# A fused alignment and expert kernel on one core: the squares of one load unit on ScalarE, square sums ahead of stores, the wave's first step between two stores, and the slot work moved

## The chip, the cores and the metric

The kernel runs on one core of a Trainium2 chip. Its time is the device time of one execution in microseconds (us). The kernel before takes 290.94 us, the median of three runs (290.82 to 291.04).

## What is computed

Four residual blocks are added to `x` (8 x 56 x 128), with a context `ctx` of 8 x 1500 x 128. Everything is float32. The change touches the first block and the preparation of the second:

```python
# block 1: dynamic time warping of the context onto the normalised tokens
D = sqrt(max(aa[:, None] + bb[None, :] - 2 * a @ b.T, 0))    # aa, bb: sums of squares of the rows
R[i, j] = D[i, j] + min(R[i-1, j], R[i, j-1], R[i-1, j-1])
# walk back from the last cell along the smallest neighbour; each token sums its context rows
x = x + tanh(g_xattn[0]) * aligned
# block 2: soft mixture of experts; its slot embeddings are normalised
se = slot_embeds / max(norm(slot_embeds), 1e-12) * sqrt(128) * gamma_slot    # 8 x 64 x 128
```

Here `a` is the context of one batch, `b` the normalised tokens. Blocks 3 (a linear attention part) and 4 (a mixture of experts, top 2 of 8) follow. Their work is not changed.

## The kernel before, in words

The program is one stream of instructions for each engine, ordered by hand, with semaphores between them. `wait_ge` blocks the whole engine behind it, and `then_inc` counts when an instruction is done. PE is TensorE, DVE is VectorE, ACT is ScalarE, POOL is GpSimd, SP issues the DMAs.

**Load phase (to about 44 us).** The context of a batch is cut into 15 lanes of 100 rows. A unit is five lanes of two batches (500 KB); there are 12 units, `u = 0..11` (`UN`), four for each third of the lanes. For each unit:

- SP loads it with four DMAs (L383). After unit 5 it issues the load of the slot embeddings (L387); the weights and small tensors follow behind all units.
- PE transposes it (`transpose_ctx`, L685), multiplies it with the tokens (`products`, L699) and turns the products back (`turned`, L710) into two PSUM banks, which are free once unit `u - 1` has been stored.
- ACT copies the transposed context (L513) and adds the tokens' square sums (`rows_out`, L524).
- POOL squares the unit's context (L466) into one of two halves of a buffer (`squares`), taken in turn by even and odd units. It waits until DVE has summed unit `u - 2`.
- DVE sums the squares (`add_squares`, L1116) and adds them while it stores the products in two parts (`store_products`, L1132) into `prod`, along diagonals. Its order is store `u - 2`, then sum `u`. Between the sum of unit 10 and store 9 it does `slot_scales` (L1140, L1141), for which ACT has squared the slot embeddings (L540, L543).

**The wave (44 to 106 us).** 70 steps of DVE (shuffle L1171, minimum L1174, scan L1179, difference L1163), each on one diagonal over 8 x 15 lanes. Each scan needs the one before and the distances of its step. The distances are made for a few steps at a time (`DSPANS`): PE transposes `prod` (L777) after all stores, ACT takes Relu and Sqrt (L554, L557). ACT and PE also make the direction weights `move_w` for the walk back (L563, L568, L574 on ACT; L749 to L767 on PE), some spans behind the wave. Between the distances of the first spans PE and ACT also prepare small weights (`weights_by_feature`) and the turned slot embeddings.

**The walk back (106 to 157 us).** 70 steps of DVE (L1193, L1194, L1200), which start when the last `move_w` is written. Then follow the masks, the aligned sums and blocks 2 to 4.

```python
            for u in range(UN + 2):
                if u >= 2:
                    store_products(u - 2)
                if u < UN:
                    add_squares(u)
                if u == 10:
                    slot_scales()
```

The copy into the first column of `move_w` (L1110) is done by DVE ahead of this loop.

## Time and profile before

| | us |
|---|---|
| median of three runs | 290.94 |
| the profiled execution | 291.17 |
| its span, first to last instruction | 289.2 |
| PE busy | 224.0 (77%) |
| DVE busy | 192.0 (66%) |
| ACT busy | 143.5 (50%) |
| POOL busy | 34.6 (12%) |

The shares are averages over the stages above, which have different limits. The views used further on are the chain of work that ended last; the timelines of single engines (start, duration, instruction, and in brackets the idle time before it with the engine that ended it); and windows of the span. Instructions of one engine overlap a little at their ends, so the time that one takes in a row of several is read from start to start. Of the page, the granted tensor clock in 40 slices is full but for the slice from 43 to 51 us and those from about 116 to 159 us.

### The profile page before, as it was taken

What the parts mean: (1) busy time and instruction counts of PE and PEld (TensorE: products, weight loads), DVE (VectorE), ACT (ScalarE), POOL (GpSimd) and SP (SyncE); (2) the same over time, 40 slices, a digit from 0 to 9 for tenths busy, and PEclk for the clock granted to TensorE, in tenths of its full rate; (3) what the DMA queues carried; (4) which work ended last, traced back from release to release, by engine and by line L of the source; (5) the groups of instructions that cost most, each with busy time, mean ns of one, the idle gap of its engine ahead of it and who ended that gap; (6) DMA issues with size and microseconds to landing.
All of it is one profiled execution on the core that took longest, in us unless ns stands there. A gap on an engine that the chain in (4) does not pass through costs nothing.

```text
span 289.2 us, 4063 instructions
## 1 busy us (share of the span) xinstructions
PE 224.0 (77%) x1230; PEld 135.5 (47%) x1230; DVE 192.0 (66%) x926; ACT 143.5 (50%) x299; POOL 34.6 (12%) x35
## 2 busy tenths in 40 slices
PE   7799989787786680000039999999999999999995
PEld 7555648444443240000029994533444795455554
DVE  7597887999999968888887977941121645221125
ACT  5677867575675370000041847785547164454330
POOL 7699840000001000000000000000000000000000
PEclk9999995999999997555559999999999999999999
DMA  6999808000000008000000000000000000430001
GB/s 142 222 214 222 211 10 275 15 3 0 0 1 1 0 3 290 0 1 0 1 0 0 3 2 0 0 2 0 0 0 3 0 2 1 121 137 0 0 0 34
DMA packets 19204, 13.86 MB, mean 48 GB/s; under 512 B 1893, under 2 KB 17006, under 8 KB 19182
## 3 DMA queue, kind: packets, MB, share of 16 engines
q1 hardware_dynamic: 19182, 13.60, 18.6%
q8 instruction: 10, 0.16, 0.2%
q14 instruction: 12, 0.10, 0.1%
HBM read 13.35 MB, written 0.24 MB: 47 GB/s over the span
## 4 chain that ended last, share of the span: by engine, by line
PE 50%; DVE 37%; SPq 6%; issue 4%; DMA 2%; ACT 1%; DVEq 0%
DVE region_w L1179 9%; PE ps L981 7%; PE ps L991 7%; DVE xsq_s L1200 6%; PE ps L870 5%; PE ps L881 5%; SPq L383 5%; DVE xsq_s L1194 4%; PE ps L801 4%; DVE xsq_s L1193 4%; DVE region_w L1171 3%; DVE region_x L1174 3%; DVE region_x L1163 2%; DMA ctx_n<-in_ctx_dram 2%; PE ps L699 2%
## 5 line engine op out<-in xcount | busy, mean ns | idle before, releaser
L790 PE MATMUL ps<-keys_x,ones 128*100 128x344 f32 x4 | 2.6, 802 | 41.3 <-ACT keys_x L587 41.3
L656 ACT ACTIVATE region_x<-ps,b_t 128x448 f32<-128x448 f32 x32 | 19.8, 633 | 21.5 <-PE ps L981 19.2
L466 POOL TENSOR_TENSOR region_x<-ctx_n 100x1280 f32<-100x1280 f32 x12 | 27.8, 2320 | 5.7 <-DVE bb_n L1107 3.7
L639 ACT ACTIVATE region_x<-ps,d_inv 128x512 f32<-128x512 f32 x32 | 19.3, 687 | 13.4 <-PE ps L870 13.4
L1179 DVE TENSOR_TENSOR_SCAN region_w<-region_x,region_w 128x100 f32<-128x100 f32 x50 | 21.3, 426 | 3.6 <-ACT region_w L557 1.3
L1321 DVE SCALAR_TENSOR_TENSOR region_d<-ps,b_t,region_d 128x448 f32<-128x448 f32 x7 | 4.7, 683 | 28.1 <-PE ps L991 22.5
L1200 DVE CUSTOM_DVE_ANT_0 xsq_s<-xsq_s,region_x 128x101 f32<-128x101 f32 x70 | 18.6, 265 | 5.9 <-ACT region_x L574 2.0
L981 PE MATMUL ps<-xt_s,region_x 128*128 128x448 f32 x56 | 22.3, 541 | 0.0
L991 PE MATMUL ps<-region_x,region_w 128*128 128x448 f32 x56 | 22.2, 539 | 0.0
L563 ACT ACTIVATE region_x<-region_x,tiny 128x500 bf16<-128x500 bf16 (+2 forms) x15 | 10.3, 684 | 22.3 <-DVE region_x L1163 22.3
L587 ACT ACTIVATE keys_x<-keys,lane_sel 128x43 f32<-128x43 f32 x8 | 1.9, 316 | 38.9 <-DVE keys L1200 38.9
L790 PEld LDWEIGHTS ps<-keys_x,ones 128*100 128x100 f32 x4 | 1.0, 277 | 42.0 <-issue 42.0
L1116 DVE TENSOR_REDUCE aa_n<-region_x 100x10 f32<-100x1280 f32 x12 | 17.8, 1480 | 3.7 <-POOL region_x L466 3.5
L1194 DVE TENSOR_SCALAR xsq_s<-key,keys 128x100 f32<-128x100 f32 x70 | 18.4, 263 | 0.0
L749 PE MATMUL ps<-region_x,neg_i 128*128 128x500 f32 (+2 forms) x22 | 11.4, 601 | 8.6 <-DVE region_w L1179 8.6
L668 PE MATMUL ps<-ident,ones 128*128 128x128 f32 x108 | 16.6, 313 | 1.7 <-POOL ident L435 1.7
L668 PEld LDWEIGHTS ps<-ident,ones 128*128 128x128 f32 x108 | 15.8, 229 | 2.5 <-POOL ident L435 1.7
L513 ACT ACTIVATE region_x<-ps 128x500 f32<-128x500 f32 x24 | 13.8, 583 | 6.3 <-PE ps L685 6.3
L1163 DVE TENSOR_TENSOR region_x<-region_w 128x100 bf16<-128x100 f32 x70 | 16.7, 238 | 0.0
L870 PE MATMUL ps<-region_x,region_d 56*128 56x512 f32 x64 | 16.2, 618 | 0.0
L881 PE MATMUL ps<-region_x,region_d 128*64 128x512 f32 x64 | 15.9, 606 | 0.0
L991 PEld LDWEIGHTS ps<-region_x,region_w 128*128 128x128 f32 x56 | 10.6, 190 | 10.4 <-issue 10.4
(194 smaller groups left out, 478.3 us busy)
## 6 DMA issues: line engine op xcount, KB each, us to landing
ctx_n<-in_ctx_dram SPq DMA_DIRECT2D x24, 240.0 KB
region_x<-in_L_ffn_W_dram SPq DMA_DIRECT2D x1, 2048.0 KB, 9.3
region_d<-wt_rows SPq DMA_DIRECT2D x8, 224.0 KB, 4.9
w_s<-in_L_ffn_w_dram SPq DMA_DIRECT2D x2, 256.0 KB, 4.3
ctx_n<-in_ctx_dram SPq DMA_DIRECT2D x24, 10.0 KB
se_n<-n_L_ffn_slot_embeds_dram SPq DMA_DIRECT2D x1, 256.0 KB, 6.0
x_s<-in_x_dram SPq DMA_DIRECT2D x2, 112.0 KB
out_dram<-x_s SPq DMA_DIRECT2D x4, 56.0 KB
```

The source lines that it names most:

```text
L466: g.tensor_tensor(squares[0:N, u % 2, :, :, :], rows, rows, ALU.mult).then_inc(sq_up, 1)
L639: a.activation(h_s[:, n % NHR, :], bank(H_BANKS[n % 4]), ACT.Gelu, scale=d_inv[:, k, 2 * t + h:2 * t + h + 1]).then_inc(h_up, 1)
L656: a.activation(tokens(ht_s[:, e % 2, q, :]), bank(hidden_bank(n))[:, 0:B * S].rearrange("p (b s) -> p b s", b=B), ACT.Gelu, bias=b1_t[:, n ...
L668: T.matmul(bank(free_bank)[:, 0:P], ones[:, :], ident[:, :], start=True, stop=True)
L870: T.matmul(bank(H_BANKS[n % 4]), disp_t[SP * h:SP * h + S, t, k * P:(k + 1) * P], xw_s[SP * h:SP * h + S, t, :], start=True, stop=True).th ...
L881: last = T.matmul(ps[SP * h:SP * h + SP, SUM_BANKS[t % 2], :], comb_t[:, k, at:at + SP], h_s[:, n % NHR, :], start=(k == 0), stop=(k == KS ...
L981: T.matmul(bank(hidden_bank(n))[:, 0:B * S], ew1_s[:, e, q * P:(q + 1) * P], tokens(xt_s[:, :]), start=True, stop=True).then_inc(eh_ps, 1)
L991: last = T.matmul(bank(4 + e % 2)[:, 0:B * S], ew2_s[:, e, q, :], tokens(ht_s[:, e % 2, q, :]), start=(q == 0), stop=(q == Q - 1))
L1163: v.tensor_tensor(side_r[:, ring(s), :], cost[:, s, 1:R], cost[:, s, 0:N], ALU.subtract).then_inc(gap_up, 1)
L1179: v.tensor_tensor_scan(cost[:, s + 1, 1:R], least(s, s + 1)[:, 0, :], cost[:, s + 1, 1:R], cost[:, s + 1, 0:1], ALU.min, ALU.add).then_inc ...
L1194: v.tensor_scalar(below[:, i % 2, 1:R], key4[:, :], keys[:, s + 1:s + 2], float(PATH), ALU.is_lt, ALU.mult).then_inc(below_up, 1)
L1200: v.tensor_tensor_reduce(hit[:, i % 2, :], below[:, i % 2, :], move_w[:, s, :], 1.0, 0.0, ALU.add, ALU.max, keys[:, s:s + 1]).then_inc(key ...
```

## The change

- **Slot load:** the DMA of the slot embeddings is issued behind all context loads, ahead of the weights.
- **Unit 6's squares:** POOL skips unit 6 (`SQ_SIDE`). ACT squares its two batches with two Square instructions behind `rows_out(5)`, into the same half of the buffer, once unit 4's sum is done.
- **Order on DVE:** from unit 8 on the sum of unit `u` comes ahead of store `u - 2`. The first step of the wave stands between stores 9 and 10. The copy into `move_w` stands behind store 11, since the squares' buffer now lies over `move_w`.
- **Early distances:** the spans of the distances are five steps each from step 0 on (14 in place of 15). PE transposes those of steps 0 to 4 in its turn of unit 7, those of steps 5 to 9 right behind the last turned products, both into bank 7; ACT takes Relu and Sqrt behind `rows_out(8)` and `rows_out(11)`. The lags of the direction weights are counted one lower, which keeps them where they were against the wave.
- **Banks:** the last unit's turned products go to banks 0 and 1 and don't wait for store 10.
- **Slot work:** ACT's squares and root stand in the wave behind `SLOTS_AT = 7`; DVE's scales between two instructions of the first step of the walk back; ACT's scaled copies, PE's transposes and the last copy behind the direction weights.

```diff
--- before.py
+++ after.py
@@ -62,12 +62,17 @@
...
-    DSPANS = [(0, 1), (1, DG)] + [(n, n + DG) for n in range(DG, STEPS, DG)]
+    DSPANS = [(n, n + DG) for n in range(0, STEPS, DG)]
+    EARLY = 2
+    EARLY_AT = 7
+    SQ_SIDE = 6
+    assert DG * EARLY <= 2 * TC and DG <= TC
     ND = len(DSPANS)
...
     SMALL_AT = 2
+    SLOTS_AT = 7
     EXIT = 16384.0
...
@@ -94,7 +99,7 @@
...
         region_x = sb("region_x", [P, B * L])
-        squares = region_x[:, 3536:3536 + 4 * TC * D].rearrange("p (r h c d) -> p r h c d", r=2, h=2, d=D)
+        squares = region_x[:, 0:4 * TC * D].rearrange("p (r h c d) -> p r h c d", r=2, h=2, d=D)
         ctx_t = region_x[:, 7072:7072 + RINGC * TN].rearrange("p (r n) -> p r n", n=TN)
...
@@ -304,6 +309,7 @@
...
         sq_up = sem("sq_up")
+        sq_side = sem("sq_side")
         under_up = sem("under_up")
...
@@ -352,10 +358,15 @@
...
-        CT_BANKS, PROD_BANKS, TURN_BANKS = (0, 1, 2), (3, 4), (5, 6)
+        CT_BANKS, PROD_BANKS = (0, 1, 2), (3, 4)
+        def turn_bank(u, k):
+            return k if u == UN - 1 else 5 + k
         SMALL_ALL = 16 * 9
         CONSTS = 6
-        SIGN_LAG, EXIT_LAG, WEIGH_LAG = 4, 5, 6
+        SIGN_LAG, EXIT_LAG, WEIGH_LAG = 3, 4, 5
         Z_BANKS, W_BANKS = (3, 4), (6, 7)
...
@@ -383,9 +394,8 @@
...
                           .then_inc(ctx_part[u], 16)
-                if u == 5:
-                    sp.dma_start(se_n[:, :, :], slot_embeds.rearrange("e t d -> (e t) d").rearrange("(k p) d -> p k d", p=P))\
-                       .then_inc(se_in, 16)
+            sp.dma_start(se_n[:, :, :], slot_embeds.rearrange("e t d -> (e t) d").rearrange("(k p) d -> p k d", p=P))\
+               .then_inc(se_in, 16)
             sp.dma_start(w1_s[:, :], w1).then_inc(w12_in, 16)
...
@@ -453,17 +463,21 @@
...
+            squared = 0
             for u in range(UN):
+                if u == SQ_SIDE:
+                    continue
                 t, q = unit(u)
...
                     pool.wait_ge(bb_up, TT)
-                if u >= 1:
-                    pool.wait_ge(sq_up, u)
+                if squared >= 1:
+                    pool.wait_ge(sq_up, squared)
                 if u >= 2:
...
                 g.tensor_tensor(squares[0:N, u % 2, :, :, :], rows, rows, ALU.mult).then_inc(sq_up, 1)
+                squared += 1
...
@@ -524,6 +538,23 @@
...
+            def distances(n, at):
+                act.wait_ge(dist_ps, n + 1)
+                s0, s1 = DSPANS[n]
+                rows = cost[:, 1 + s0:1 + s1, 1:R]
+                a.activation(rows, spread(at, s1 - s0), ACT.Relu).then_inc(relu_up, 1)
+                act.wait_ge(relu_up, n + 1)
+                a.activation(rows, rows, ACT.Sqrt).then_inc(dist_up, 1)
+            def squares_side(h):
+                t, q = unit(SQ_SIDE)
+                act.wait_ge(ctx_part[SQ_SIDE], 64)
+                act.wait_ge(aa_pool, SQ_SIDE - 1)
+                a.activation(squares[0:N, SQ_SIDE % 2, h, :, :], ctx_v[0:N, 2 * q + h, TC * t:TC * t + TC, :],
+                             ACT.Square).then_inc(sq_side, 1)
             for u in range(UN + 1):
...
@@ -533,28 +564,17 @@
...
                     rows_out(u - 1)
-                if u == 8:
-                    act.wait_ge(se_in, 16)
-                    for k in range(KS):
-                        a.activation(se_t[:, k * D:(k + 1) * D], se_n[:, k, :], ACT.Square,
-                                     accum_out=se_sq[:, k:k + 1]).then_inc(se_sum, 1)
-                    act.wait_ge(se_sum, KS)
-                    a.activation(se_r[:, :], se_sq[:, :], ACT.Sqrt, scale=1.0 / D).then_inc(se_root, 1)
-                if u == 11:
-                    act.wait_ge(se_inv, 1)
-                    for k in range(KS):
-                        a.activation(se_n[:, k, :], se_n[:, k, :], ACT.Copy, scale=se_r[:, k:k + 1]).then_inc(se_up, 1)
+                if u == SQ_SIDE:
+                    squares_side(0)
+                    squares_side(1)
+                if u == EARLY_AT + 2:
+                    distances(0, 7)
+                if u == UN:
+                    distances(1, 7)
             for n in range(WEIGH_LAG + NSP):
-                if n < ND:
-                    act.wait_ge(dist_ps, n + 1)
-                    s0, s1 = DSPANS[n]
-                    rows = cost[:, 1 + s0:1 + s1, 1:R]
-                    a.activation(rows, bank(n % 3)[:, 0:(s1 - s0) * N].rearrange("p (s n) -> p s n", n=N),
-                                 ACT.Relu).then_inc(relu_up, 1)
-                    act.wait_ge(relu_up, n + 1)
-                    a.activation(rows, rows, ACT.Sqrt).then_inc(dist_up, 1)
+                if EARLY <= n < ND:
+                    distances(n, n % 3)
                 if 0 <= n - SIGN_LAG < NSP:
...
@@ -571,6 +591,8 @@
...
                     act.wait_ge(weigh_ps, m + 1)
+                    if m == 0:
+                        act.wait_ge(aa_pool, UN)
                     a.activation(move_w[:, s0:s1, 1:R], spread(W_BANKS[m % 2], s1 - s0),
...
@@ -578,9 +600,20 @@
...
                     a.activation(b12_t[:, :], bank(7)[:, 2 * D:2 * D + E * Q + E], ACT.Copy).then_inc(small_up, 1)
-                    act.wait_ge(small_ps, 2)
-                    a.activation(se_t[:, :], bank(5), ACT.Copy, scale=gam_s[:, 0:1]).then_inc(small_up, 1)
+                if n == SLOTS_AT:
+                    act.wait_ge(se_in, 16)
+                    for k in range(KS):
+                        a.activation(se_t[:, k * D:(k + 1) * D], se_n[:, k, :], ACT.Square,
+                                     accum_out=se_sq[:, k:k + 1]).then_inc(se_sum, 1)
+                    act.wait_ge(se_sum, KS)
+                    a.activation(se_r[:, :], se_sq[:, :], ACT.Sqrt, scale=1.0 / D).then_inc(se_root, 1)
+            act.wait_ge(se_inv, 1)
+            for k in range(KS):
+                a.activation(se_n[:, k, :], se_n[:, k, :], ACT.Copy, scale=se_r[:, k:k + 1]).then_inc(se_up, 1)
+            act.wait_ge(small_ps, 2)
+            a.activation(se_t[:, :], bank(5), ACT.Copy, scale=gam_s[:, 0:1]).then_inc(small_up, 1)
...
@@ -704,25 +737,38 @@
...
                 for k, (c0, c1) in enumerate(TURNED):
-                    if u >= 1:
+                    if 1 <= u < UN - 1:
                         pe.wait_ge(prod_up, 2 * (u - 1) + k + 1)
                     for c in range(c0, c1):
-                        last = T.transpose(bank(TURN_BANKS[k])[0:N, (c - c0) * TP:(c - c0 + 1) * TP],
+                        last = T.transpose(bank(turn_bank(u, k))[0:N, (c - c0) * TP:(c - c0 + 1) * TP],
                                            rows_s[0:TP, u % 2, c * N:(c + 1) * N], ident[0:TP, 0:TP])
...
                 pe.wait_ge(small_in, SMALL_ALL)
+                pe.wait_ge(relu_up, EARLY)
                 for h in range(2):
...
                 T.transpose(bank(7)[:, 2 * D + E * Q:2 * D + E * Q + E], b2_s[:, :], ident[0:E, 0:E]).then_inc(small_ps, 1)
+            def slots_by_feature():
                 pe.wait_ge(se_up, KS)
...
                 last.then_inc(small_ps, 1)
+            def step_rows(n, at):
+                s0, s1 = DSPANS[n]
+                pe.wait_ge(prod_up, min(2 * UN, 2 * PAIRS * (n + 1)))
+                for s in range(s0, s1):
+                    last = T.transpose(bank(at)[:, (s - s0) * N:(s - s0 + 1) * N], prod[0:N, :, s],
+                                       ident[0:N, 0:N])
+                last.then_inc(dist_ps, 1)
...
@@ -736,6 +782,11 @@
...
                     turned(u - 2)
+                if u == EARLY_AT:
+                    step_rows(0, 7)
+                if u == UN + 1:
+                    pe.wait_ge(relu_up, 1)
+                    step_rows(1, 7)
...
@@ -757,7 +808,7 @@
...
                 if m == 0:
-                    pe.wait_ge(small_up, 3)
+                    pe.wait_ge(small_up, 2)
                 if m >= 2:
...
@@ -769,14 +820,10 @@
...
             for n in range(WEIGH_LAG + NSP):
-                if n < ND:
-                    if n >= 3:
+                if EARLY <= n < ND:
+                    if n >= EARLY + 3:
                         pe.wait_ge(relu_up, n - 2)
-                    s0, s1 = DSPANS[n]
-                    for s in range(s0, s1):
-                        last = T.transpose(bank(n % 3)[:, (s - s0) * N:(s - s0 + 1) * N], prod[0:N, :, s],
-                                           ident[0:N, 0:N])
-                    last.then_inc(dist_ps, 1)
+                    step_rows(n, n % 3)
                 if n == SMALL_AT:
...
@@ -784,6 +831,7 @@
...
+            slots_by_feature()
             pe.wait_ge(relu_up, ND)
...
@@ -1107,18 +1155,19 @@
...
-            v.tensor_copy(move_w[:, :, 0:1], hop[:, None, 0:1].to_broadcast([P, STEPS, 1])).then_inc(own_side, 1)
             def add_squares(u):
                 t, q = unit(u)
-                dve.wait_ge(sq_up, u + 1)
+                if u == SQ_SIDE:
+                    dve.wait_ge(sq_side, 2)
+                else:
+                    dve.wait_ge(sq_up, u + 1 if u < SQ_SIDE else u)
                 v.tensor_reduce(aa_v[0:N, 2 * q:2 * q + 2, 1 + TC * t:1 + TC * t + TC], squares[0:N, u % 2, :, :, :],
...
-            def by_batch(k, count):
-                base = bank(TURN_BANKS[k])[0:N, 0:1]
+            def by_batch(u, k, count):
+                base = bank(turn_bank(u, k))[0:N, 0:1]
                 return bass.AP(tensor=base.tensor, offset=base.offset,
...
@@ -1130,7 +1179,7 @@
...
                     v.tensor_tensor(diagonal(q, TC * t + c0, TC * t + c1),
-                                    by_batch(k, c1 - c0),
+                                    by_batch(u, k, c1 - c0),
                                     aa_v[0:N, 2 * q:2 * q + 2, at:at + c1 - c0, None].to_broadcast([N, 2, c1 - c0, S]),
...
@@ -1140,16 +1189,6 @@
...
-            dve.wait_ge(dve_c, done[0])
-            dve.wait_ge(pads, 3)
-            for u in range(UN + 2):
-                if u >= 2:
-                    store_products(u - 2)
-                if u < UN:
-                    add_squares(u)
-                if u == 10:
-                    slot_scales()
             from_above = [i if i % LPB == 0 else i - 1 for i in range(32)]
...
@@ -1163,8 +1202,8 @@
...
-            dve.wait_ge(prod_ps, UN)
-            for s in range(STEPS):
+            def wave_step(s):
                 if s >= 1:
...
@@ -1180,6 +1219,21 @@
...
                 side(s)
+            dve.wait_ge(dve_c, done[0])
+            dve.wait_ge(pads, 3)
+            for u in range(UN + 2):
+                if SQ_SIDE + 2 <= u < UN:
+                    add_squares(u)
+                if u >= 2:
+                    store_products(u - 2)
+                if u < SQ_SIDE + 2:
+                    add_squares(u)
+                if u == UN - 1:
+                    wave_step(0)
+            v.tensor_copy(move_w[:, :, 0:1], hop[:, None, 0:1].to_broadcast([P, STEPS, 1])).then_inc(own_side, 1)
+            for s in range(1, STEPS):
+                wave_step(s)
             dve.wait_ge(exit_ps, (STEPS - 2 * DG) // DG)
@@ -1193,6 +1247,8 @@
...
                                 ALU.is_lt, ALU.mult).then_inc(below_up, 1)
+                if i == 0:
+                    slot_scales()
                 for n in range(NSP):
...
```

## Rows read from the trace of the kernel before

**Rows 1.** The chain that ended last, in order of time: start, us, what.
```profile
43.92 1.14 PE ps L777 x5
...
47.05 0.43 DVE region_w L1179
```

**Rows 2.** Timeline of DVE: start, us, instruction, idle before and its releaser.
```profile
9.55 0.32 DVE L1110 CAST region_x<-hop 128x70 f16<-128x70 f32 x1
...
23.69 0.80 DVE L1132 TENSOR_TENSOR region_d<-ps,aa_n 100x336 f32<-100x336 f32 x2 [0.24 <-PE ps L710]
24.41 1.49 DVE L1116 TENSOR_REDUCE aa_n<-region_x 100x10 f32<-100x1280 f32 x1
...
30.69 1.48 DVE L1116 TENSOR_REDUCE aa_n<-region_x 100x10 f32<-100x1280 f32 x1
...
39.15 0.43 DVE L1140 TENSOR_SCALAR se_r<-se_r 128x4 f32<-128x4 f32 x1
...
40.42 1.48 DVE L1116 TENSOR_REDUCE aa_n<-region_x 100x10 f32<-100x1280 f32 x1
41.82 0.79 DVE L1132 TENSOR_TENSOR region_d<-ps,aa_n 100x336 f32<-100x336 f32 x2
43.06 0.81 DVE L1132 TENSOR_TENSOR region_d<-ps,aa_n 100x336 f32<-100x336 f32 x2 [0.44 <-PE ps L710]
...
45.02 0.43 DVE L1179 TENSOR_TENSOR_SCAN region_w<-region_x,region_w 128x100 f32<-128x100 f32 x1 [0.91 <-ACT region_w L557]
...
46.19 0.42 DVE L1179 TENSOR_TENSOR_SCAN region_w<-region_x,region_w 128x100 f32<-128x100 f32 x1 [0.35 <-ACT region_w L557]
```

**Rows 3.** Timeline of POOL, its 12 squares.
```profile
9.79 21.95 POOL L466 TENSOR_TENSOR region_x<-ctx_n 100x1280 f32<-100x1280 f32 x9 [3.73 <-DVE bb_n L1107]
32.34 7.23 POOL L466 TENSOR_TENSOR region_x<-ctx_n 100x1280 f32<-100x1280 f32 x3 [0.60 <-DVE aa_n L1116]
```

**Rows 4.** Timeline of PE in the load phase (units 2, 3, 6, 8 and 11).
```profile
13.16 1.08 PE L685 MATMUL ps<-ident,ctx_n 100*128 100x100 f32 x10 [0.62 <-DMA ctx_n<-in_ctx_dram]
...
23.07 0.72 PE L710 MATMUL ps<-ident,region_x 120*100 120x120 f32 x5
24.41 1.08 PE L685 MATMUL ps<-ident,ctx_n 100*128 100x100 f32 x10 [0.63 <-DMA ctx_n<-in_ctx_dram]
...
36.41 0.72 PE L710 MATMUL ps<-ident,region_x 120*100 120x120 f32 x5
36.97 1.02 PE L685 MATMUL ps<-ident,ctx_n 100*128 100x100 f32 x10
```

**Rows 5.** Timeline of SP's queue: the issue of the slot load.
```profile
15.89 0.42 SPq L387 DMA_DIRECT2D se_n<-n_L_ffn_slot_embeds_dram  x1
```

**Rows 6.** Timeline of ACT in the load phase.
```profile
26.53 0.68 ACT L524 ACTIVATE region_x<-ps,bb_n 128x500 f32<-128x500 f32 x1 [0.18 <-PE ps L699]
...
31.53 0.68 ACT L524 ACTIVATE region_x<-ps,bb_n 128x500 f32<-128x500 f32 x1 [0.18 <-PE ps L699]
32.10 0.30 ACT L540 ACTIVATE se_t<-se_n 128x128 f32<-128x128 f32 x1
...
33.52 0.57 ACT L513 ACTIVATE region_x<-ps 128x500 f32<-128x500 f32 x1
```

**Rows 7.** Groups by form, 6 to 52 us: count, busy us, mean ns.
```profile
L557 ACT ACTIVATE region_w<-region_w 128x500 f32<-128x500 f32 x4 | 2.5, 622 | 0.1
...
L557 ACT ACTIVATE region_w<-region_w 128x100 f32<-128x100 f32 x1 | 0.3, 287 | 0.0
```

**Rows 8.** Timelines: ACT in the wave, DVE's first back step; the page's group L790.
```profile
66.83 0.71 ACT L563 ACTIVATE region_x<-region_x,tiny 128x500 bf16<-128x500 bf16 x1 [1.56 <-DVE region_x L1163]
...
108.30 0.27 DVE L1200 CUSTOM_DVE_ANT_0 xsq_s<-xsq_s,region_x 128x101 f32<-128x101 f32 x1 [1.97 <-ACT region_x L574]
...
L790 PE MATMUL ps<-keys_x,ones 128*100 128x344 f32 x4 | 2.6, 802 | 41.3 <-ACT keys_x L587 41.3
```

**Rows 9.** Window 42 to 44: busy of PE, PEld, DVE, ACT, POOL, PEclk, DMA share, GB/s.
```profile
42.00:44.00 2.00, 0.77 (x6) 0.57 (x6) 1.56 (x7) 0.00 (x0) 0.00 (x0) 0.92 0.00 0
```

## Prediction

> **What bounds the kernel now.** I read the chain of waits first, because an engine's busy share says little in a kernel made of stages. Up to unit 8 PE carries it; then DVE, through the last square sums and stores, with one hop to PE and back; then one group of PE transposes (43.92) and ACT's Relu and Sqrt; and from 45.0 us DVE's scans [rows 1, 2]. The wave is 70 steps with nothing loose between them, one scan every 0.86 us (46.19, 47.05), and the walk back can't begin before it ends. So whatever brings step 1's scan (46.19) forward brings the end forward by as much, as long as the late stages keep their lengths.
>
> Then the timelines of DVE, GpSimd, PE and ACT, to see what sets that scan. DVE: a square sum (L1116) takes 1.40 us from start to next start (40.42 to 41.82), a store of two parts (L1132) 0.72 (23.69 to 24.41) [rows 2]. GpSimd: 2.32 us of squares a unit, one every 2.45, nine without a gap from 9.79, so unit 8 at 29.42; then a stall to 32.34 before unit 9, 1.65 us after the square sum of unit 7 began (30.69) [rows 2, 3]. Its last squares end at 32.34 + 7.23 = 39.57, but their sum starts only at 40.42: DVE does the slot scales and store 9 first. PE: unit 6's transposes at 24.41, after 0.63 us of waiting for data, and unit 11's at 36.97: 2.51 us a unit and no slack [rows 4].
>
> **Part 1: the slot load leaves the middle of the context loads.** It is 512 x 128 floats, 256 KB, half a unit (500 KB), issued at 15.89 ahead of unit 6 [rows 5]. PE began unit 2 at 13.16 and unit 6 at 24.41, both after waiting for their data [rows 4]: 11.25 us for four and a half units, so 1.25 us for the half; unit 6 would land near 23.1. PE is free for it 0.56 us after unit 3's turned transposes began (23.07; the same step lasts from 36.41 to 36.97), at 23.63 [rows 4]. PE, and ACT behind it, move 24.41 - 23.63 = 0.78 us earlier. If the slot load was not what held unit 6, they move by 0; both ends stay for the range.
>
> **Part 2: unit 6's squares on ACT.** GpSimd loses one of 12 squares (2.45 us). ACT gets two Squares of 100x640 behind rows_out(5), which moves from 26.53 to 25.75 and lets the next instruction start 0.57 later (31.53 to 32.10): 26.32 [rows 6]. No row shows a Square of 640. Sqrt on SBUF data took 0.287 and 0.622 us for 100 and 500 elements [rows 7], 0.84 ns an element, so 0.74 us for 640; a following instruction starts 0.1 us before the end of the one ahead (31.53 + 0.68 against 32.10 [rows 6]): 0.64 + 0.74 = 1.38 for the pair. Bounds: 1.1 (0.6 each) to 1.8 (0.9 each). No table load: the slot Squares follow a copy without one [rows 6]. The Trainium skill, "ScalarE: Activation LUTs", section "What ACT_TABLE_LOAD costs", gives 186 ns + 0.833 ns an element; by an estimate from it a Square would be 0.72 us, and the sum would gain another 0.04.
>
> The pair ends at 27.70, so the square sum of unit 6 starts at 27.73, where DVE reached it before. ACT's next copy comes late by less than the pair; the slot Squares held it for 1.42 us (32.10 to 33.52 [rows 6]), and PE still took 2.51 us a unit over that stretch. They leave it.
>
> GpSimd: unit 7 can't start before unit 5's sum is done, 24.41 + 1.65 = 26.06. Unit 8 shares its half of the buffer with unit 6 and waits for that sum: 27.73 + 1.65 = **29.38**, before 29.42. Then, at 2.45 a unit, unit 11 starts at 36.74 and ends at 39.07: only 0.50 earlier, all of it the stall before unit 9. (Unit 7's sum starts near 29.85, so unit 9 at 31.83 doesn't wait again.)
>
> **Part 3: sums ahead of stores.** Each sum from unit 8 starts 0.03 us after its squares (9.79 + 5 x 2.454 + 2.32 = 24.38, sum at 24.41 [rows 2, 3]). Unit 10's is at 36.65, store 8 at 38.05, unit 11's sum at **39.10** instead of 40.42: 1.32 earlier. What is queued behind the sums that now wait is the stores, and behind these PE's turned transposes: turned(9) needs store 8's first part, about 38.5, and PE reaches it near 38.7. PE itself gets five transposes for steps 0 to 4 in unit 7's turn, 0.56 us by those of L710, which eat most of the 0.78: unit 11's transposes start at 36.75. That isn't on the path, but leaves PE 0.2 us of slack.
>
> **Part 4: from the last sum to the wave.** Before, 40.42 to scan 1 at 46.19: 5.77 us, with waits for PE (0.44), for the first distances (0.91) and for the second (0.35) in it [rows 2]. After, on DVE, in its order: sum 1.40, store 9 0.72, wave step 0 0.86, store 10 0.72, store 11 0.73, the copy into move_w 0.25 (0.32 busy where it stood, in idle time; bounds 0.20 to 0.32 [rows 2]), and 0.31 from step 1's shuffle to its scan: 4.99. Scan 1 is at 39.10 + 4.99 = **44.09**.
> What covers the waits that go: store 9's first part is done near 41.0, PE's three transposes release DVE 0.62 later (23.07 to 23.69 [rows 2, 4]), so turned(10) is ready at 41.7 and store 10 begins at 42.1: step 0 is its cover, with 0.4 to spare. Turned(11) goes to free banks and waits for no store: ready near 42.3, needed at 42.8. The distances of steps 0 to 4 are made near 35.5. Those of 5 to 9: PE at 42.3, at most 1.14 (43.92 [rows 1]), ACT about 1.2: 44.7, needed at scan 5, 44.09 + 4 x 0.86 = 47.5. Steps 10 on need store 11 (43.5): near 46.4, needed at 51.8.
>
> **Part 5: the slot work.** ACT's Squares and root (1.42 us) go into the wave, where ACT waits 1.56 us before a Sign [rows 8]; late behind them are distances fetched some 20 steps ahead: nothing. DVE's scales (0.43 busy and a short reciprocal [rows 2]) come before the first back step's reduce, which waited 1.97 us for ACT [rows 8]: nothing; without that cover, 0.6. Copies, transposes and se_t run at the start of the walk back, in which PE waits 41.3 us [rows 8]. SP issues the same DMAs, the weights one place behind se_n and needed long after.
>
> **Sum.** GpSimd's stall 0.50 + last sum ahead of the scales and store 9 (1.32 - 0.50 = 0.82) + shorter tail (5.77 - 4.99 = 0.78) = 2.10 us. The profiled execution took 291.17 us with a span of 289.2, so 1.97 lies around it and doesn't change: span 287.1, 289.07 for that execution. It stands 0.23 above the median, 290.94; the median becomes **288.84**.
>
> **Rivals.**
> (a) *Unit 6 lands no earlier.* For: no row shows the slot load's own rate. Against: PE waited for unit 6 alone among the later units, and its 0.63 us is less than what half a unit takes. The squares come 0.78 later and pass one to one through GpSimd's chain: gain 1.3, 289.6.
> (b) *The tensor clock falls sooner.* Its mean was 0.92 between 42 and 44, with PE busy 0.77 of 2 us [rows 9], so it fell to 1.2 GHz at the end of the gap. Changed, PE waits about 0.7 us before turned(10). At 1.2 GHz the five transposes took 1.14 instead of about 0.6, so the two groups would end 0.5 to 1.0 later against 0.4 and 0.5 of slack: a loss of 0.1 to 0.6, 289.2. Against: the gaps before it are shorter than before. The Trainium skill, "TensorE: Matmul & The Clock Gate", Part 1, says that recent activity holds the clock and idleness takes it away; by that rule turned(10) and (11) are at risk only if more of the gaps lie ahead of them than did.
> (c) *Slower: ACT's squares hold the chain.* All hangs on unit 6's sum, and each microsecond of the pair passes to scan 1. The change loses from a pair of 1.38 + 2.10 = 3.5 us on. At 2.32 us each, what GpSimd takes for a whole unit [rows 3], the pair is 4.64 and the time 290.94 - 2.10 + 3.26 = 292.1. Against: every ACT row.
> (d) *The change does nothing:* ring waits in the wave take the early start back. Against: the scans keep 0.86 once the first two waits are over. 290.9.
> (e) *More gain:* a shorter pair, with unit 6's sum right behind store 4 (about 27.0): 288.1.
>
> **How the numbers follow.** Forecast 0.62, (a) 0.16, (b) 0.08, (c) 0.06, (d) 0.03, (e) 0.05. The forecast's own bounds are 288.5 to 289.3 (pair 1.1 to 1.8, the copy, PE's slack). The range takes in (e), (b) and (a) with a margin: 287.9 to 289.9; (c) and (d) are left out. About 0.2% (0.6 us) is what a measurement of this kernel can tell from no change. Faster: 0.62 + 0.16 + 0.08 + 0.05 = 0.91; same 0.03; slower 0.06.
>
> **What would show it.** Right: unit 6's transposes at 23.6; two Squares of about 0.74 at 26.3; GpSimd's unit 8 at 29.4 and its last end at 39.1; unit 11's sum at 39.1; no idle on DVE from it to scan 1, at 44.1; then 0.86 a step; the first reduce of the walk back still waiting for ACT. Wrong: GpSimd's unit 8 later than 30; DVE idle before store 10 or 11, released by L710; idle before scan 5; the scales ending after ACT's last move_w copy.

## The result

The changed kernel takes 288.42 us (median of four runs, 288.30 to 288.61), the kernel before 290.88 in the same comparison (four runs, 290.67 to 291.04). The ratio is 0.9917, 95% interval 0.9899 to 0.9934: 2.4 us faster, between 1.9 and 2.9. The forecast was 288.84. A second comparison, with six runs of the changed kernel and eleven of the one before, gave 0.9922 (0.9906 to 0.9938). The profiled execution took 288.39 us with a span of 286.6.

### The profile page after: what moved, and what is told of

Its sections match the earlier page's. It is cut to its first block, busy times and chain, and to the rows that moved or that the text cites. A ratio compares the mean times of both kernels' runs of the same rounds, so it can differ in the third digit from the quotient of the medians.

```text
span 286.6 us, 4073 instructions
## 1 busy us (share of the span) xinstructions
PE 224.6 (78%) x1230; PEld 136.0 (47%) x1230; DVE 191.1 (67%) x926; ACT 144.6 (50%) x299; POOL 32.4 (11%) x34
## 4 chain that ended last, share of the span: by engine, by line
PE 52%; DVE 34%; issue 4%; POOL 3%; SPq 2%; DMA 2%; ACT 1%; DVEq 0%; POOLq 0%; ACTq 0%
DVE region_w L1218 10%; PE ps L1029 7%; PE ps L1039 7%; PE ps L918 5%; PE ps L929 5%; DVE xsq_s L1256 5%; PE ps L849 4%; DVE xsq_s L1248 4%; PE ps L701 4%; POOL region_x L479 3%; DVE region_w L1210 3%; DVE xsq_s L1247 3%; DVE region_x L1213 3%; DVE region_x L1202 2%; DMA ctx_n<-in_ctx_dram 2%
## 5 line engine op out<-in xcount | busy, mean ns | idle before, releaser
L479 POOL TENSOR_TENSOR region_x<-ctx_n 100x1280 f32<-100x1280 f32 x11 | 25.5, 2322 | 6.5 <-DVE bb_n L1155 3.3
L1218 DVE TENSOR_TENSOR_SCAN region_w<-region_x,region_w 128x100 f32<-128x100 f32 x50 | 21.3, 426 | 2.5
L1165 DVE TENSOR_REDUCE aa_n<-region_x 100x10 f32<-100x1280 f32 x12 | 17.8, 1486 | 6.3 <-POOL region_x L479 5.7
L701 PE MATMUL ps<-ident,ones 128*128 128x128 f32 x108 | 17.4, 324 | 1.7 <-POOL ident L445 1.7
L800 PE MATMUL ps<-region_x,neg_i 128*128 128x500 f32 (+2 forms) x22 | 12.0, 629 | 7.9 <-DVE region_w L1218 7.9
L701 PEld LDWEIGHTS ps<-ident,ones 128*128 128x128 f32 x108 | 16.6, 239 | 2.5 <-POOL ident L445 1.7
```

What stands on the lines that cost most here:

```text
L479: g.tensor_tensor(squares[0:N, u % 2, :, :, :], rows, rows, ALU.mult).then_inc(sq_up, 1)
L701: T.matmul(bank(free_bank)[:, 0:P], ones[:, :], ident[:, :], start=True, stop=True)
L1218: v.tensor_tensor_scan(cost[:, s + 1, 1:R], least(s, s + 1)[:, 0, :], cost[:, s + 1, 1:R], cost[:, s + 1, 0:1], ALU.min, ALU.add).then_inc ...
```

## The profile after

Timeline of DVE in the changed kernel, from unit 5's sum to step 2's scan ("scan 1" is the scan of step 1). The lines answer to [rows 2]; L1165 is the square sum, L1181 the store, L1218 the scan.

```profile
24.04 1.49 DVE L1165 TENSOR_REDUCE aa_n<-region_x 100x10 f32<-100x1280 f32 x1 [0.26 <-POOL region_x L479]
...
26.79 1.49 DVE L1165 TENSOR_REDUCE aa_n<-region_x 100x10 f32<-100x1280 f32 x1 [0.55 <-ACT region_x L555]
...
38.16 1.49 DVE L1165 TENSOR_REDUCE aa_n<-region_x 100x10 f32<-100x1280 f32 x1 [0.26 <-POOL region_x L479]
39.56 0.79 DVE L1181 TENSOR_TENSOR region_d<-ps,aa_n 100x336 f32<-100x336 f32 x2
...
40.70 0.42 DVE L1218 TENSOR_TENSOR_SCAN region_w<-region_x,region_w 128x100 f32<-128x100 f32 x1
...
41.20 1.51 DVE L1181 TENSOR_TENSOR region_d<-ps,aa_n 100x336 f32<-100x336 f32 x4
42.63 0.32 DVE L1234 CAST region_x<-hop 128x70 f16<-128x70 f32 x1
...
43.14 0.43 DVE L1218 TENSOR_TENSOR_SCAN region_w<-region_x,region_w 128x100 f32<-128x100 f32 x1
...
44.00 0.43 DVE L1218 TENSOR_TENSOR_SCAN region_w<-region_x,region_w 128x100 f32<-128x100 f32 x1
```

From the last sum at 38.16 DVE goes through store 9, step 0, stores 10 and 11 and the copy to scan 1 at 43.14 with none of the three waits that [rows 2] has there. Scan 1 moved from 46.19 by 3.05 us.

GpSimd's squares in the changed kernel, which answer to [rows 3]:

```profile
9.39 14.61 POOL L479 TENSOR_TENSOR region_x<-ctx_n 100x1280 f32<-100x1280 f32 x6 [3.27 <-DVE bb_n L1155]
25.69 2.32 POOL L479 TENSOR_TENSOR region_x<-ctx_n 100x1280 f32<-100x1280 f32 x1 [1.69 <-DVE aa_n L1165]
28.44 9.69 POOL L479 TENSOR_TENSOR region_x<-ctx_n 100x1280 f32<-100x1280 f32 x4 [0.43 <-DVE aa_n L1165]
```

Units 7 and 8 wait for DVE's sums. The last four run without a gap and end at 38.13. PE and ACT around unit 6, answering to [rows 4, 6]:

```profile
12.64 1.08 PE L718 MATMUL ps<-ident,ctx_n 100*128 100x100 f32 x10 [0.55 <-DMA ctx_n<-in_ctx_dram]
...
22.76 1.02 PE L718 MATMUL ps<-ident,ctx_n 100*128 100x100 f32 x10
...
27.76 0.82 PE L769 MATMUL ps<-ident,region_d 100*128 100x100 f32 x5
...
40.20 1.20 PE L743 MATMUL ps<-ident,region_x 120*100 120x120 f32 x10 [0.65 <-DVE region_d L1181]
```

```profile
25.40 1.35 ACT L555 ACTIVATE region_x<-ctx_n 100x640 f32<-100x640 f32 x2
```

PE doesn't wait for unit 6 any more. The turned products of units 10 and 11 run as one group at full clock (granted clock 1.00 from 40 to 42; 40.20, ten in 1.20 us) behind the one wait of 0.65 us.

The late stretch lost a part of this. The last keys are ready 3.05 us earlier than before (153.85 against 156.90), but the first mask only 2.55 us (155.99 against 158.54). PE in the changed kernel:

```profile
146.16 2.58 PE L838 MATMUL ps<-keys_x,ones 128*100 128x344 f32 x4 [39.09 <-ACT keys_x L620]
148.54 6.39 PE L701 MATMUL ps<-ident,ones 128*128 128x128 f32 x40
154.76 0.55 PE L844 MATMUL ps<-keys_x,ones 128*100 128x112 f32 x4
```

and in the kernel before:

```profile
149.21 2.59 PE L790 MATMUL ps<-keys_x,ones 128*100 128x344 f32 x4 [41.32 <-ACT keys_x L587]
151.59 5.26 PE L668 MATMUL ps<-ident,ones 128*128 128x128 f32 x40
157.24 0.63 PE L796 MATMUL ps<-keys_x,ones 128*100 128x112 f32 x4 [0.38 <-DVE keys_x L1205]
```

The fillers are 20 products on constant data (40 passes in the profile, L701 and L668), there to keep PE busy ahead of the last key products. They took 6.39 us against 5.26, and the key products, which in the kernel before waited for the keys, now waited for the fillers.

## Experiments

All times are given beside the kernel before of the same comparison. One quantity carries most readings: the distance from the start of unit 6's square sum to scan 1. In the changed kernel it is 43.14 - 26.79 = 16.35 us, in the kernel before 46.19 - 27.76 = 18.43 (18.21 in its second trace, e5). "u6" is the start of unit 6's transposes on PE.

### e1: the changed kernel once more

No edit.

> The changed kernel itself, profiled once more. In its first trace scan 1 stands at 43.14, not at 44.09, and GpSimd's first squares at 9.39 against 9.79 in the kernel before. Theory A (the early start belongs to the execution, not to the change): the first squares move by some tenths again, scan 1 moves with them, and scan 1 minus the first squares stays near 33.75. Theory B (the copy into move_w that left the start makes it earlier): 9.39 again. The late stretch: the tensor clock rose 5.9 us after PE's first product of the walk back in the first trace, 3.7 us in the kernel before; if that is chance, it moves here by itself.

288.20 against 290.44. First squares at 9.39 again, scan 1 at 43.20, 16.36 from unit 6's sum (26.84). The fillers took 5.41 us this time, PE waited 0.23 us for the keys, and the first mask came 1.64 us after them. So the 0.5 us of the late stretch was that execution's. The experiments that follow show 9.79 without the copy ahead of the squares (e2, e3, e4) and 9.39 with it (e10), so theory B falls.

### e5: the kernel before once more

No edit.

> The kernel before, profiled once more. Between the two first traces scan 1 moved by 3.05 us, the forecast had 2.10, and 0.87 of the difference is already there at unit 6's transposes (22.76, forecast 23.63), which no edit of the change touches. Theory A, the loads' landing differs between executions and the first trace of the kernel before was a late one: unit 2's transposes come before 13.16 and scan 1 before 46.19, by up to 0.9. Theory B, the change itself brings the first units forward: unit 2 at 13.1 and scan 1 at 46.2 again. Time 290.4 on this chip by either.

290.92 against 290.62, for the same code: ratio 1.0013 (1.0004 to 1.0022). Differences of 0.3 us between experiments therefore mean nothing here; I read smaller ones from the traces only. PE at units 2 and 6:

```profile
12.72 1.08 PE L685 MATMUL ps<-ident,ctx_n 100*128 100x100 f32 x10 [0.59 <-DMA ctx_n<-in_ctx_dram]
...
24.05 1.08 PE L685 MATMUL ps<-ident,ctx_n 100*128 100x100 f32 x10 [0.77 <-DMA ctx_n<-in_ctx_dram]
```

Unit 2 starts 0.44 us earlier than in [rows 4], unit 6 0.36, scan 1 (45.60) 0.59. Over all traces of this study unit 2's transposes start between 12.46 and 13.16; the latest is the trace that the forecast was made from. So the landing of the loads does differ between executions (theory A), and the changed kernel's first units (12.64 and 12.54) come no earlier than that spread allows. Between the second traces of the two kernels, e5 and e1, scan 1 moved by 2.40 us.

### e2: the slot load ahead of unit 6 again

```diff
-            sp.dma_start(se_n[:, :, :], ...
-               .then_inc(se_in, 16)
+                if u == 5:
+                    sp.dma_start(se_n[:, :, :], ...
+                       .then_inc(se_in, 16)
```

> The changed kernel with the slot load back behind unit 5. If the load held unit 6 (the forecast's part 1), unit 6's transposes come 0.8 us later, ACT's Squares and the rest of GpSimd's chain with them: scan 1 0.8 us later, time +0.8. Rival (a), that it didn't hold unit 6: 0.0.

288.85, +0.65 against e1 in the same comparison.

```profile
23.50 1.08 PE L719 MATMUL ps<-ident,ctx_n 100*128 100x100 f32 x10 [0.48 <-DMA ctx_n<-in_ctx_dram]
```

The wait for unit 6's data is back, scan 1 stands at 43.94 (+0.74), again 16.36 behind unit 6's sum. Rival (a) of the forecast is out.

### e10: the slot load late, alone, in the kernel before

The opposite of e2's diff, applied to the kernel before.

> The kernel before with the slot load behind all context loads and nothing else. Theory 1, unit 6 is held by it there as well: PE no longer waits for unit 6's data (0.63 and 0.77 us in its two traces), the transposes of unit 11 and all behind them come about 0.8 us earlier, and as GpSimd has some room: time -0.5 to -0.8. Theory 2, in the kernel before GpSimd's 12 squares set the end of the loads, so that an earlier PE gives at most the stall before unit 9 (0.2 to 0.6 us): -0.2 to -0.4.

294.65 against 290.88: 3.8 us slower by the medians, 3.3 by the ratio (1.0113, 1.0088 to 1.0139). Both theories missed the wait that decides. ACT in unit 8's turn:

```profile
34.90 0.31 ACT L539 ACTIVATE se_t<-se_n 128x128 f32<-128x128 f32 x1 [4.05 <-DMA se_n<-n_L_ffn_slot_embeds_dram]
```

The slot Squares stand in ACT's queue ahead of the next unit's copies, and their data now comes after all units. ACT blocks for 4.05 us, PE behind it for 3.33, DVE for 5.43. The load can only go late because the Squares go late too.

GpSimd in the same trace:

```profile
9.39 29.33 POOL L465 TENSOR_TENSOR region_x<-ctx_n 100x1280 f32<-100x1280 f32 x12 [3.27 <-DVE bb_n L1106]
```

Its stall before unit 9, 0.60 us in [rows 3], is gone with nothing changed but the place of the load: unit 7's sum now starts at 29.33 instead of 30.69.

### e3: unit 6's squares on GpSimd

```diff
-                if u == SQ_SIDE:
-                    continue
...
-                if u == SQ_SIDE:
-                    squares_side(0)
-                    squares_side(1)
...
-                if u == SQ_SIDE:
-                    dve.wait_ge(sq_side, 2)
-                else:
-                    dve.wait_ge(sq_up, u + 1 if u < SQ_SIDE else u)
+                dve.wait_ge(sq_up, u + 1)
```

> The changed kernel with unit 6's squares on GpSimd as before, all else kept. GpSimd would run 12 squares without a gap from 9.4: the last ends near 9.4 + 11 x 2.454 + 2.32 = 38.7 against 38.13, so +0.6 if GpSimd's chain sets scan 1. If ACT's squares are what the change lives on, it would be GpSimd's whole 2.45. If PE sets scan 1: 0.0.

289.06, +0.86 against e1 (0.6 by the ratios, 0.9944 and 0.9922); scan 1 at 44.12, +0.92.

```profile
9.79 29.31 POOL L477 TENSOR_TENSOR region_x<-ctx_n 100x1280 f32<-100x1280 f32 x12 [3.73 <-DVE bb_n L1150]
```

Twelve squares without a gap end at 39.10, as expected but for the start, which is 9.79 instead of 9.39. That 0.4 us passes to scan 1 here and doesn't in the changed kernel, where units 7 and 8 wait anyway (e4: 9.79 and 43.32). ACT's squares are worth 0.5 to 0.9 us by that start, not the 2.45 they save GpSimd. Without them scan 1 stands at 44.12, where the forecast had put it with them (44.09).

### e8: ACT's pair of Squares twice

```diff
                     squares_side(1)
+                    act.wait_ge(sq_side, 2)
+                    squares_side(0)
+                    squares_side(1)
...
-                    dve.wait_ge(sq_side, 2)
+                    dve.wait_ge(sq_side, 4)
```

> The changed kernel with ACT's two Squares of unit 6 done twice, the sum waiting for both pairs. The forecast's rival (c) has each microsecond of the pair go one to one to scan 1: the pair takes 1.35, so unit 8 on GpSimd starts near 29.8, scan 1 near 44.5, time +1.3. If the chain through unit 6 is not what sets scan 1: +0.5 or less. PE may stall for ACT's late copies as well; then more than 1.4.

289.25 against 290.62 (ratio 0.9956; e1 had 0.9922, so +1.0).

```profile
27.96 1.49 DVE L1168 TENSOR_REDUCE aa_n<-region_x 100x10 f32<-100x1280 f32 x1 [1.35 <-ACT region_x L555]
...
44.32 0.43 DVE L1221 TENSOR_TENSOR_SCAN region_w<-region_x,region_w 128x100 f32<-128x100 f32 x1
```

Again 16.36 from unit 6's sum to scan 1. Scan 1 is 1.12 us behind e1's although u6 was 0.28 earlier (22.54 against 22.82): 1.40 us for a second pair of 1.40. The chain through unit 6's sum sets the start of the wave, one to one.

### e6: each store ahead of the sum

```diff
-                if SQ_SIDE + 2 <= u < UN:
-                    add_squares(u)
...
-                if u < SQ_SIDE + 2:
+                if u < UN:
                     add_squares(u)
```

> The changed kernel with each store ahead of the sum on DVE again; step 0 stays between stores 9 and 10. The forecast put 0.82 us on the last sum going ahead: by that +0.8. Walked through with the changed kernel's rows: store 9's turned products are ready at 37.85 + 0.62 = 38.5, so it ends at 39.2, the last sum starts there instead of at 38.2 but store 9 is then done already: scan 1 0.1 to 0.3 later, time +0.2.

288.61 against 290.62 (0.9926). Unit 6's sum at 27.65, scan 1 at 44.33: 16.68, so the order is worth 0.33 us. The forecast's 0.82 for "ahead of the scales and store 9" would leave 0.49 for the scales, which are gone from this stretch here too; that is a difference and no measurement. In the kernel before they took 0.57 us from start to start (39.15 to 39.72).

The profiled execution was the slowest of its five (289.29), and its start shows why:

```profile
23.63 1.02 PE L718 MATMUL ps<-ident,ctx_n 100*128 100x100 f32 x10
```

Unit 2's transposes came at 13.00 and unit 6's at 23.63, without a wait for data and at the very time that the forecast had; the edit touches nothing ahead of unit 8. Over all traces with the changed place of the load and of the slot work u6 lies between 22.51 (e9) and 23.63 (e6).

### e7: step 0 behind store 11

```diff
-                if u == UN - 1:
-                    wave_step(0)
...
-            for s in range(1, STEPS):
+            for s in range(STEPS):
                 wave_step(s)
```

> The changed kernel with wave step 0 behind store 11, no longer between stores 9 and 10. If step 0 covers the wait for turned(10), as the forecast says, DVE idles from 40.3 to 40.8 (PE's start 40.20 + 0.62) and scan 1 comes 0.5 us later. If it covers nothing: 0.0. A wait before store 11 is possible (turned(11) ready near 41.4): up to 0.1 more.

288.63 against 290.62 (0.9932).

```profile
40.89 1.51 DVE L1181 TENSOR_TENSOR region_d<-ps,aa_n 100x336 f32<-100x336 f32 x4 [0.44 <-PE ps L743]
```

The wait for turned(10) is there, 0.44 us; 16.96 to scan 1 (26.80 to 43.76), 0.6 more than in the changed kernel. Stores 10 and 11 still run as one group of four, so store 11's wait stays away without step 0. That the free banks do this is argued: no run puts them back.

### e9: the early distances late as well

```diff
-                if u == EARLY_AT + 2:
+                if u == UN:
                     distances(0, 7)
-                if u == UN:
                     distances(1, 7)
...
-                if u == EARLY_AT:
+                if u == UN + 1:
+                    pe.wait_ge(prod_up, 2 * UN)
                     step_rows(0, 7)
-                if u == UN + 1:
                     pe.wait_ge(relu_up, 1)
...
```

The edit of e7 is in it too.

> e7 (step 0 behind store 11) with the first two groups of distances made behind store 11 too, as in the kernel before: PE's five transposes wait for store 11, ACT's Relu and Sqrt follow. To be read against e7. From store 11's end about 0.6 to 1.1 us for PE and 1.2 for ACT pass before scan 0, of which the copy and the shuffle cover 0.4: scan 0 and scan 1 1.4 to 1.9 us later than in e7 (measured from the start of unit 6's sum: 16.96 there). The second group hides behind steps 0 to 4, so no wait before scan 5. Time +1.5 against e7. If the early distances were only moving a wait: +0.5 or less.

290.86 against 290.88: ratio 1.000 (0.9991 to 1.001).

```profile
44.85 0.42 DVE L1217 TENSOR_TENSOR_SCAN region_w<-region_x,region_w 128x100 f32<-128x100 f32 x1 [2.05 <-ACT region_w L548]
```

Scan 1 is 19.18 behind unit 6's sum (26.53 to 45.71), 2.22 more than in e7, above the 1.4 to 1.9 expected: the five transposes took 1.09 us, with the granted clock falling over them (mean 0.85 between 42 and 43, 0.50 between 43 and 44), ACT 1.24, and both fall between store 11 and the scan. The kernel before lost 0.91 + 0.35 there; its first group was a single step, with an ACT Sqrt of 0.29 us in place of 0.62 [rows 7]. Without the early distances, and without step 0 between the stores, which needs them, the rest of the change gains nothing that can be measured.

### e4: fewer fillers ahead of the last keys

```diff
-    KEYS_WARM, MASK_WARM, NORM_WARM = 20, 7, (1, 2, 2)
+    KEYS_WARM, MASK_WARM, NORM_WARM = 14, 7, (1, 2, 2)
```

> The changed kernel with 14 instead of 20 filler products ahead of the last key products. In its trace the fillers end at 154.9 while the keys are ready at 154.2, and the first mask comes 2.14 us after them instead of 1.64. If the fillers at the low clock cost these 0.5 us: -0.5 to -0.3, and the gap is 1.6 again. If the clock has to rise later for it: the mask stage's first products take twice as long and the gain is lost, 0.0 or +0.5.

288.10, 0.1 less than e1: not resolved, since e1 didn't suffer from the fillers either. Keys to first mask: 1.64 us, PE waiting 1.74 for the keys.

### e11 and e12: three parts in the squares' buffer

```diff
-        squares = region_x[:, 0:4 * TC * D] ... r=2 ...
+        squares = region_x[:, 0:6 * TC * D - 0] ... r=3 ...
...
-                if u >= 2:
-                    pool.wait_ge(aa_pool, u - 1)
+                if u >= 3:
+                    pool.wait_ge(aa_pool, u - 2)
...
-                act.wait_ge(aa_pool, SQ_SIDE - 1)
+                act.wait_ge(aa_pool, SQ_SIDE - 2)
```

(`% 2` becomes `% 3` where the parts are chosen; e12 has e4's 14 fillers besides.)

> The changed kernel with three parts in the squares' buffer instead of two, so that unit u's squares wait for the sum of unit u - 3. It takes away GpSimd's two stalls (1.69 us before unit 7, 0.4 before unit 8), in which the chain through unit 6's sum lies. If that chain sets scan 1: GpSimd's last squares end near 37.0 instead of 38.1, and then PE is next, its last turned products ready near 41.0: scan 1 near 42.2, time -0.9. If PE is already as late as GpSimd: -0.2.

> e11 with 14 filler products instead of 20 ahead of the last key products. Its load phase is e11's. Keys to first mask: 1.64 us always, where 20 fillers gave 2.14 in one trace of the changed kernel and 1.75 in e6. Against e11: 0.0 to -0.2, and a narrower spread of times. The best of both if the two add up: -1.0 against the changed kernel.

e11: 287.32 against 290.88, ratio 0.9874 (0.9860 to 0.9889); e12: 287.45, ratio 0.9879 (0.9865 to 0.9893). Against the changed kernel's 0.9917 and 0.9922 that is 1.1 to 1.4 us by the ratios; by the medians, 288.42 and 288.20, 0.8 to 1.1. DVE in e11:

```profile
36.93 1.48 DVE L1165 TENSOR_REDUCE aa_n<-region_x 100x10 f32<-100x1280 f32 x1
38.71 0.81 DVE L1181 TENSOR_TENSOR region_d<-ps,aa_n 100x336 f32<-100x336 f32 x2 [0.30 <-PE ps L743]
```

GpSimd no longer waits for a sum. DVE now waits for PE before store 9, and the chain of waits goes through PE's transposes and products without a break from the landing of unit 2's load (PE starts on it at 12.95) to the turned products of unit 9. Scan 1 is 42.43 with u6 at 23.00 in e11, 42.25 with 22.82 in e12: 19.43 both times, where the changed kernel has 20.38. So PE is the next bound, 0.95 us below GpSimd's chain. Fewer fillers change nothing that can be measured: from the keys to the first mask pass 1.64 us in both.

Taken away one at a time, the parts cost at scan 1 0.74 us (slot load, e2), 0.92 (ACT's squares, e3), 0.33 (order, e6), 0.6 (step 0, e7) and 2.2 (early distances, e9 against e7). Together that is far more than the 2.4 gained, so these are not shares of the gain: what one part brings depends on the others being there.

## Why the prediction was right, and where its sum was off

- **What bounds it: right.** Scan 1 decides. From it to the first reduce of the walk back pass 62.11 us before (46.19 to 108.30) and 62.09 after (43.14 to 105.23), and the last keys came as much earlier as scan 1.
- **Part 1, the slot load: mechanism right.** 0.78 forecast, 0.65 to 0.74 in e2. What was off is the anchor, "PE is free for it at 23.63": u6 came at 22.76, with units 2 to 6 at 2.53 us each. 23.63 was built on unit 3's products of one execution, whose loads had landed late. Of the 0.94 us by which unit 6's sum came early (26.79 against 27.73) this term holds 0.87; scan 1 came 0.95 earlier than 44.09. The change has no part in it: e5, the kernel before, starts 0.4 to 0.6 earlier as well, and e6, with the late load, has u6 at 23.63 and the sum at 27.65. The forecast took one draw from a spread of 1.1 us as fixed.
- **Part 2: the size of the pair right, its worth not seen.** The pair took 1.35 us against 1.38. By an estimate from the figures of the Trainium skill, "ScalarE: Activation LUTs", section "What ACT_TABLE_LOAD costs", a Square of 640 takes 0.72 us; the trace has 0.73 for each of the two, so row and page agree. Unit 8 started 1.65 after unit 6's sum, as worked out. e8 shows the one-to-one passage on which rival (c) was priced; its condition didn't come. But by the forecast's own numbers ACT's squares gave almost nothing: all twelve on GpSimd without a stall end at 9.79 + 11 x 2.454 + 2.32 = 39.10, against its 39.07. The "stall 0.50" in its sum goes with the slot load, as e10's twelve squares without a gap show, and e3 ends them at 39.10. That the squares still gave 0.5 to 0.9 us comes from the earlier u6: GpSimd's own chain can't use an earlier unit 6, the one through ACT can. This gain is luck as far as the forecast goes.
- **Parts 3 and 4: right in the sum.** From the last sum to scan 1 4.98 us, forecast 4.99: step 0 took 0.92 instead of 0.86 (40.28 to 41.20), the copy 0.11 (42.63 to 42.74, below the bound of 0.20) instead of 0.25, and from the shuffle to scan 1 0.40 passed instead of 0.31. That these three cancel is luck. From unit 6's sum to scan 1 16.35, forecast 16.36. The covers held: DVE had no wait before stores 10 and 11, and e7 and e9 show what stands behind them, 0.6 and 2.2 us.
- **Part 5: nothing, as forecast, but for one omission.** DVE's scales took 0.17 and 0.18 us inside the wait for ACT (1.69 left of 1.97), and the walk back starts 2.81 us after the last scan in both kernels. The forecast priced this part at nothing and didn't say that part 1 depends on it: e10 shows 3.8 us of loss without it.
- **The sum, 2.10 against 2.46 measured.** In the first traces: 3.05 at scan 1, less 0.50 lost at the fillers, 2.55. Both deviations belong to those executions. Between e5 and e1 it is 2.40: u6 came 1.23 earlier (forecast 0.78), and the stretch from u6 to scan 1 was 1.17 shorter (forecast 1.32, 21.78 to 20.46; measured 21.55 to 20.38). Of the 0.23 that e5 has less there than the first trace, 0.22 is in the two waits for distances, 0.83 + 0.21 against 0.91 + 0.35: e5 kept the full clock from 42 to 46, the first trace had a mean of 0.50 from 44 to 46.
- **Rivals.** (a) is excluded by e2, (d) by the result. (b) didn't come: the turned products of units 10 and 11 ran at a granted clock of 1.00, behind a wait of 0.65 us where the kernel before had one of 1.19. The clock fell between 42 and 44 (mean 0.75), after them and behind a further wait of 0.79; in e1 the same code kept 1.00 over these two microseconds, so the place of the fall differs between executions. The rule of the Trainium skill, "TensorE: Matmul & The Clock Gate", Part 1, that recent activity holds the clock, is in line with this; no run here tests it. (c) stays out by the pair's 1.35 us. (e) was near in size for the wrong reason: unit 6's sum came at 26.79, near its 27.0, not by a shorter pair but by an earlier unit 6, and the time lies between its 288.1 and the forecast's 288.84.

## What to carry to other kernels

Find the one chain that feeds the serial stage and measure a fixed distance on it, here from unit 6's sum to scan 1: it stayed at 16.35 or 16.36 us in five traces (the changed kernel, e1, e2, e4, e8) while scan 1 itself moved by 1.2, from 43.14 to 44.32. Take the arrival of loads from more than one execution before adding up tenths. When an engine gives work away, compute when it would have ended if it had kept the work and only the other parts had changed; the difference is what the move is worth. And when a load is moved back in its queue, look for each instruction that waits for it, and for what stands behind that instruction on its engine.

## What the runs showed of the hardware beyond the forecast

- The loads of the same program landed up to 0.7 us apart between executions (unit 2's transposes 12.46 to 13.16), and GpSimd's first squares started at 9.39 (three traces) or within 0.01 of 9.79 (the other eleven).
- The granted clock rose from 0.50 (1.2 GHz) to 1.00 (2.4 GHz) in the walk back at different distances from PE's first product. Windows of 1 us, PE only: busy, PEclk, DMA share, GB/s. In the kernel before (first product 149.21):

```profile
152.00:153.00 1.00, 1.00 (x7) 0.55 0.00 0
```

and in the changed kernel (first product 146.16):

```profile
152.00:153.00 1.00, 1.00 (x10) 0.89 0.00 0
```

Means of 0.55 and 0.89 put the rise near 152.9 and 152.2: 3.7 and 6.1 us after PE had begun. The same working gives 3.1 in e5, 4.0 in e1 and 5.2 in e6, all with 20 fillers. The 2.4 us of difference, spent at 1.2 GHz, made the fillers 1.1 us longer and cost 0.5 us on the path in that execution (e1: 5.41 us of fillers and no loss).
